# Weight loads, PSUM banks and transposes in other places: a decay attention and mixture-of-experts kernel

## The edit

Five places change. The broadcast reciprocals of chunks 2 and 3 ("ex") go to x's transpose bank and to the denominators' bank instead of the ring. The shared expert's loads get a semaphore for each kind, and are put between the last parts of `w_out`. Expert 1 is loaded from GpSimd's queue, the others from ScalarE's at every third unit. The turn of a unit's hidden values is issued inside the next gate product, behind its third product, and ScalarE takes the high half of the turned values ahead of the next silu. The gates of the last block's first two tiles, their stores, and the down and up products of the second last job change their order.

```diff
 def expand(n):
     pe.wait_ge(s["rden_s"], n + 1)
     for c in chunks:
-        if n < NB - 1:
+        if n == NB - 1:
+            ps = last_bank(c, "a_s", 0)
+        elif c < 2:
             items[(n, c, "ex")] = len(release)
             ps = bank(pe, "a_s", n * KC + c + 1)
+        elif c == 2:
+            turn_free()
+            turned.append((s["a_s"], n * KC + c + 1))
+            ps = turn[:, :, :].rearrange("p k q -> p (k q)")
         else:
-            ps = last_bank(c, "a_s", 0)
+            pe.wait_ge(s["den_max"], n + 1)
+            ps = ps_den
...
-def product(ps, a, w, n, start, stop):
+def product(ps, a, w, n, start, stop, inside=None):
     for q, (i, j, k) in enumerate(steps):
+        if q == 3 and inside is not None:
+            inside()
...
+# sum_heads: the bank of the denominators is free when chunk 3 is divided
-    pe.wait_ge(s["den_max"], n)
+    pe.wait_ge(s["a_s"], n * KC)
...
 # TensorE, units
             down_product(0, 0, shared_down(0), True, False, True)
-            gate(last)
...
-                gate_product(u + 1, t_next, t_next % 2, gate_w)
-                turn_hidden(u)
+                gate_product(u + 1, t_next, t_next % 2, gate_w, inside=lambda: turn_hidden(u))
                 up_product(u + 1, t_next % 2, up_w)
                 if u == 1:
-                    gate(last + 1)
+                    gate(last)
...
                 down_product(u, t, shared_down(half), half == 0, half == 1, t == 0)
+                if u == 1:
+                    gate(last + 1)
...
 # TensorE, jobs
-                if ahead >= 1:
+                if ahead == 2:
                     up_product(u + 1, 1 - b, up_w)
                 down_product(u, NT + r, ...)
+                if ahead == 1:
+                    up_product(u + 1, 1 - b, up_w)
...
 # SyncE
-for m in range(QKV_PARTS + 1, PARTS):
-    load_part(m)
-sp.wait_ge(s["over_0"], 1)
-for dst, src in loads:                 # gate, up, down of the shared expert
-    sp.dma_start(dst, src).then_inc(s["shared_in"], 16)
+load_shared(GATE_AT, sw_gate, "shared_g")
+load_part(QKV_PARTS + 1)
+load_shared(UP_AT, sw_up, "shared_u")
+load_part(QKV_PARTS + 2)
+sp.wait_ge(s["over_0"], 1)
+for h in range(HALVES):
+    load_shared_down(h)
+load_part(QKV_PARTS + 3)
...
 # GpSimd
-pool.memset(routed_raw[0:OVER, 1:E, DOWN_AT + (FC - 1) * D:EXPERT], 0.0).then_inc(s["over_0"], 1)
+pool.memset(routed_raw[0:OVER, 1, DOWN_AT + (FC - 1) * D:EXPERT], 0.0).then_inc(s["over_0"], 1)
+load_expert(pool, 1)
 ...                                    # constants of the routing
+pool.memset(routed_raw[0:OVER, 2:E, DOWN_AT + (FC - 1) * D:EXPERT], 0.0).then_inc(s["over_0"], 1)
...
 # ScalarE
 def square(m):
+    if m < SHARED_PIECES:
+        act.wait_ge(*((s["shared_g"], 16), (s["shared_u"], 16), (s["shared_d"], 16 * DOWN_DMAS))[kind])
     if m == 0:
-        act.wait_ge(s["shared_in"], 16 * SHARED_DMAS)
         act.wait_ge(s["over_0"], 1)
...
 for u in range(2, HALVES * NT):
+    upper_hidT(u)
     gate_silu(u + 1, ...)
-    upper_hidT(u)
-    for e in range(1, E):
-        if u == max(3 * (e - 1), 4):
+    for e in range(2, E):
+        if u == 3 * e - 1:
             load_expert(act, e)
```

More of the change, by code:

```diff
@@ L236, in preln_decay_attention_moe @@
         turn_h = psum("turn_h", [P, 4, P], stack=pm)
-        ps_g = psum("ps_g", [P, 512], stack=pm)
         psum("ps_free", [P, 512], stack=pm)
@@ L241, in preln_decay_attention_moe @@
         ps_rt = psum("ps_rt", [P, 512], stack=pm)
+        ps_g = psum("ps_g", [P, 512], stack=pm)
         ps_norm = psum("ps_norm", [P, 512], stack=pm)
@@ L249, in preln_decay_attention_moe @@
             al_s out_mm xr0 xr1 x2_s stat2 var2 veps2 rstd2_s shift2_s norm2_s hi2_s xn2_s xg0 xg1 gw_sq_s gw_mm gw_set
-            gw_h_s gw_l_s gate_mm logit_s x2_out0 x2_out1 xn2_out0 xn2_out1 pad_out cst_a cst_b shared_in
+            gw_h_s gw_l_s gate_mm logit_s x2_out0 x2_out1 xn2_out0 xn2_out1 pad_out cst_a cst_b shared_g shared_u shared_d
             over_0 w0 w1 w2 w3 w4 w5 w6 w7 square_s fold_s norm_mm max_s set_s upper_s split_s
@@ L259, in preln_decay_attention_moe @@
         ps_rank, ps_acc = ps_rt[:, 0:2 * P], ps_rt[:, 2 * P:2 * P + 3 * JW]
-        SHARED_DMAS = 2 + 2 * HALVES
+        DOWN_DMAS = 2 * HALVES
         FIRST_TABLE = 4
@@ L453, in sum_heads @@
                               start=True, stop=True, tile_position=(0, DH * cc)).then_inc(s["den_mm"], 1)
-            last_banks = [(turn[:, :, :].rearrange("p k q -> p (k q)"), None), (ring[2], 2), (ring[4], 4), (ring[1], 1)]
+            last_banks = [(turn[:, :, :].rearrange("p k q -> p (k q)"), None), (ring[1], 1), (ring[3], 3), (ring[0], 0)]
             def last_bank(c, freed_by, value):
@@ L520, in product, with gate_product @@
                 return ins
-            def gate_product(u, t, tb, w, first=False):
+            def gate_product(u, t, tb, w, first=False, inside=None):
                 pe.wait_ge(s[f"xin{tb}"], 8 * (t - tb) + 16)
@@ L525, in gate_product @@
                     pe.wait_ge(s["silu_s"], u)
-                product(ps_g[:, 0:F], x_halves(tb), w, KC, True, True).then_inc(s["g_mm"], 1)
+                product(ps_g[:, 0:F], x_halves(tb), w, KC, True, True, inside).then_inc(s["g_mm"], 1)
             def up_product(u, tb, w, first=False):
@@ L653, in _ @@
             pe.wait_ge(s["split_s"], SHARED_PIECES)
-            pe.wait_ge(*release[ring_use(0)])
+            pe.wait_ge(*release[ring_use(4)])
             gate_w, up_w = shared_unit(0)
             gate_product(0, 0, 0, gate_w, True)
-            pe.wait_ge(*release[ring_use(3)])
+            pe.wait_ge(*release[ring_use(2)])
             up_product(0, 0, up_w, True)
@@ L706, in job_step @@
                     gate_w, up_w = routed_unit(r + 1)
-                    gate_product(u + 1, NT + r + 1, 1 - b, gate_w)
-                turn_hidden(u)
-                if ahead >= 1:
+                    gate_product(u + 1, NT + r + 1, 1 - b, gate_w, inside=lambda: turn_hidden(u))
+                else:
+                    turn_hidden(u)
+                if ahead == 2:
                     up_product(u + 1, 1 - b, up_w)
@@ L786, in _, with load_shared, load_shared_down @@
             load_x(TPB + 1)
-            loads = [(shared[:, GAP + HALVES * at:GAP + HALVES * (at + GU)].rearrange("p (k f) -> p k f", f=HALVES * F),
-                      src.rearrange("(k p) f -> p k f", p=P)) for at, src in ((GATE_AT, sw_gate), (UP_AT, sw_up))]
-            for h in range(HALVES):
-                loads += down_parts(shared_raw[HALVES * 2 + h], sw_down[h * F:(h + 1) * F, :])
-            for m in range(QKV_PARTS + 1, PARTS):
-                load_part(m)
-            sp.wait_ge(s["over_0"], 1)
-            for dst, src in loads:
-                sp.dma_start(dst, src).then_inc(s["shared_in"], 16)
+            def load_shared(at, src, done):
+                sp.dma_start(shared[:, GAP + HALVES * at:GAP + HALVES * (at + GU)]
+                             .rearrange("p (k f) -> p k f", f=HALVES * F),
+                             src.rearrange("(k p) f -> p k f", p=P)).then_inc(s[done], 16)
+            def load_shared_down(h):
+                for dst, src in down_parts(shared_raw[HALVES * 2 + h], sw_down[h * F:(h + 1) * F, :]):
+                    sp.dma_start(dst, src).then_inc(s["shared_d"], 16)
+            load_shared(GATE_AT, sw_gate, "shared_g")
[3 more added lines that the diff above has]
+            sp.wait_ge(s["over_0"], 1)
+            for h in range(HALVES):
+                load_shared_down(h)
+            load_part(QKV_PARTS + 3)
             for n in range(NB + 2):
@@ L813, in _ @@
                     turn_tile(1)
[L814 to L817, removed]
+                if n == NB:
+                    store_tile((n - 1) * TPB)
+                    store_tile((n - 1) * TPB + 1)
+                    turn_rows((n - 1) * TPB)
+                    turn_rows((n - 1) * TPB + 1)
+                elif n:
+                    for j in (0, 1):
+                        if n < NB:
+                            store_tile((n - 1) * TPB + j)
+                            turn_rows((n - 1) * TPB + j)
                 if n == NB:
@@ L1059, in square @@
                     act.wait_ge(s[f"w{x}"], 16 * 4)
-                elif x == 0 and kind == 2:
-                    act.wait_ge(s["over_0"], 2)
+                elif x <= 1 and kind == 2:
+                    act.wait_ge(s["over_0"], 2 + x)
                 if m:
@@ L1187, in _ @@
                     gate_silu(u + 1, job_silu[:, 0:1])
-                upper_hidT(u)
-                for e in range(1, E):
-                    if u == max(3 * (e - 1), 4):
-                        act.wait_ge(s["over_0"], 3)
+                for e in range(2, E):
+                    if u == 3 * e - 1:
+                        act.wait_ge(s["over_0"], 4)
                         load_expert(act, e)
@@ L1315, in last_bank @@
             def last_bank(c):
```

(9 more changed lines are left out.)

## The computation

```python
x = x + attn(layernorm(x))          # x: (2, 1024, 512)
#   q, k, v = split(h @ w_qkv); q, k = elu(q) + 1, elu(k) + 1
#   run_kv, run_k = decayed running sums over time of k * v and k
#   out = (q * run_kv / max(sum_over_head(q * run_k), 1e-6)) @ w_out
x = x + moe(layernorm(x))           # 2048 tokens, 8 experts of width 352, top 2
#   scores = softmax(h @ gate_w); the two best experts and their scores
#   out = sum of the two: score * (silu(h @ w_gate[e]) * (h @ w_up[e])) @ w_down[e]
#         + (silu(h @ sw_gate) * (h @ sw_up)) @ sw_down        # width 704
```

## Where the time went without the edit

| | |
|---|---|
| TensorE (PE) busy | 658.3 us, 94% |
| VectorE (DVE) busy | 426.1 us, 61% |
| ScalarE (ACT) busy | 258.2 us, 37% |
| GpSimd (POOL) busy | 232.2 us, 33% |
| DMA moved | 86.89 MB, 123 GB/s |
| TensorE busy, 18 to 70 us | 42.19 of 52 us, clock 0.88 |
| TensorE busy, 70 to 122 us | 49.33 of 52 us, clock 0.97 |
| TensorE busy, 262 to 300 us | 33.38 of 38 us, clock 0.96 |
| TensorE busy, 460 to 690 us (jobs) | 228.69 of 230 us, clock 1.00 |
| 72 projection products in a row, in the chain of waits at 212 us | 16.92 us |
| last two scatters leave GpSimd | 689.31 and 694.65 us |

### Its profile

The page is one execution under the profiler, slowest core; times in us unless marked ns, Lnnn a source line. Parts: engine busy times, 40 slices in busy tenths (PEclk is TensorE's granted clock), DMA queues, the critical chain, the costliest instruction groups (busy, mean ns, idle before and its releaser), DMA issues.

```text
span 703.9 us, 11766 instructions
## 1 busy us (share of the span) xinstructions
PE 658.3 (94%) x3797; PEld 431.8 (61%) x3798; DVE 426.1 (61%) x746; ACT 258.2 (37%) x397; POOL 232.2 (33%) x269
## 2 busy tenths in 40 slices
PE   7968899989999989899999999999999999999992
PEld 7746577668767656465665565666566565656561
DVE  7746986998898854587777777633333333333331
ACT  5335353354452435246655765411111111111110
POOL 6300112133011335233542444234444444444421
PEclk9988999999999999999999999999999999999997
DMA  6560003433243596985765232457777777777753
GB/s 225 191 221 30 1 30 91 118 92 77 75 119 90 184 210 139 275 181 157 176 172 158 39 64 46 83 103 133 133 133 133 134 130 132 134 136 129 134 88 42
DMA packets 111236, 86.89 MB, mean 123 GB/s; under 512 B 79280, under 2 KB 86448, under 8 KB 111200
## 3 DMA queue, kind: packets, MB, share of 16 engines
q1 hardware_dynamic: 88848, 43.94, 25.4%
q0 software_dynamic: 12272, 27.34, 22.9%
q10 hardware_dynamic: 10080, 15.14, 7.3%
HBM read 44.45 MB, written 23.33 MB: 96 GB/s over the span
## 4 chain that ended last, share of the span: by engine, by line
PE 57%; DVE 7%; DMA 2%; issue 2%; ACT 1%; ACTq 1%; SPq 1%; POOL 0%; POOLq 0%; DVEq 0%
PE ps_y L518 18%; PE ps_g L518 16%; PE ps_u L518 16%; PE ring L391 4%; PE turn_h L538 3%; DVE routed L1433 1%; ACTq L373 1%; DMA xg_odd<-xn_hl 1%; PE ps_norm L403 1%; DMA out_dram<-y_job,job_tok 1%; DMA out_dram<-x 1%; DVE hid L1380 0%; DVE den L1313 0%; POOL squares L956 0%; ACT squares L1064 0%
## 5 line engine op out<-in xcount | busy, mean ns | idle before, releaser
L1373 DVE TENSOR_TENSOR hidT<-turn_h,hidT 128x384 f16<-128x384 f32 x71 | 39.5, 556 | 110.8 <-ACT hidT L1100 110.6
L949 POOL DMA_INDIRECT out_dram<-y_job,job_tok x39 | 61.9, 1586 | 110.9 <-DVE y_job L1718 98.1
L1096 ACT ACTIVATE silu<-ps_g,job_silu 128x352 f32<-128x352 f32 x39 | 21.6, 555 | 189.5 <-PE ps_g L518 189.5
L391 PE MATMUL ring<-xnT_h,wq_h 128*128 128x512 f32 x192 | 81.8, 426 | 9.0 <-DVE run_kv L1279 4.1
L518 PE MATMUL ps_y<-routed,hidT 128*128 x351 | 82.1, 379 | 1.3 <-DVE hidT L1373 1.3
L391 PE MATMUL ring<-xnT_h,wq_l 128*128 128x512 f32 x192 | 79.4, 413 | 0.0
L391 PE MATMUL ring<-xnT_l,wq_h 128*128 128x512 f32 x192 | 79.0, 411 | 0.0
L518 PE MATMUL ps_g<-routed,x_in 128*128 x468 | 76.4, 313 | 0.0
L518 PE MATMUL ps_u<-routed,x_in 128*128 x468 | 76.2, 313 | 0.0
L859 POOL TENSOR_SCALAR var_eps<-mean_var 128x1 f32<-128x1 f32 x32 | 12.0, 376 | 190.5 <-DVE mean_var L1359 100.5
L956 POOL TENSOR_TENSOR squares<-squares 128x704 bf16<-128x704 bf16 (+1 forms) x24 | 42.3, 1763 | 93.5 <-ACT squares L1064 93.5
(11 more groups left out here) (232 smaller groups left out, 1086.7 us busy)
## 6 DMA issues: line engine op xcount, KB each, us to landing
routed<-in_L_ffn_w_gate_dram ACTq DMA_DIRECT2D x7, 704.0 KB, 4.8
routed<-in_L_ffn_w_up_dram ACTq DMA_DIRECT2D x7, 704.0 KB, 8.0
x_res<-in_L_attn_x_dram SPq DMA_DIRECT2D x18, 256.0 KB, 3.3
out_dram<-x SPq DMA_DIRECT2D x16, 256.0 KB, 3.3
xn_scratch<-xn_hl SPq DMA_DIRECT2D x16, 256.0 KB, 2.4
out_dram<-y_job POOLq DMA_DIRECT2D x16, 256.0 KB, 4.1
x_in<-in_L_attn_x_dram SPq DMA_DIRECT2D x14, 256.0 KB, 2.7
routed<-in_L_ffn_w_down_dram ACTq DMA_DIRECT2D x7, 512.0 KB, 9.7
```

Of the source, the lines that this page charges most:

```text
L391: ins = pe.matmul(ps, a, b, start=(i == 0), stop=(i == len(steps) - 1))
L949: pool.indirect_dma_start(out[:, :], bass.IndirectOffsetOnAxis(job_tok[:, r:r + 1], 0), y_job[:, b, :], None, compute_op=ALU.add).then_inc ...
L1096: act.activation(silu[:, :], ps_g[:, 0:F], ACT.Silu, scale=by).then_inc(s["silu_s"], 1)
L1373: dve.tensor_tensor(hidT[:, 1], turn_h[:, 0:FC, :], hidT[:, 0], ALU.subtract).then_inc(s["hidT_s"], 1)
```

## Forecast, written ahead of the run

TensorE was taken to bound the kernel, 658.3 us busy of a 703.9 us span. Terms of 8.4 + 4.6 + 2.5 + 2.5 + 1 + 1.2 = 20.2 us were cut to 17 us: 687 us, range 681 to 694.

## On the chip

The kernel now needs 2.7% less time.

The kernel after takes 686.02 us against 704.3 us before, medians of four runs each; the ratio is 0.9732, with a 95% interval of 0.967 to 0.9795. One execution of the four took 1117.49 us at a granted clock of 0.556 and is left out of the ratio; the median of the other three is 684.72 us. The profiled execution took 684.72 us, with a span of 683.0 us against 703.9 us: 20.9 us less.

What follows compares the result with a forecast made beforehand.

Steps and rivals of the forecast that it cites:

- The stall and its wake of slow products: Before the first column norms: TensorE's 6.33 us wait and eleven slow products behind it (2.1 us) go, 8.4 us off.
- TensorE's next wait: At 59.8 us, behind the first column norms: 2.38 us, belongs to VectorE's order of work and stays.
- The ring of PSUM banks: Three waits for a ring bank, 4.1 us, go mostly; with VectorE 85 to 89% busy there, 2.5 us off.
- Expert 1's loads: Norms of expert 0's up weights: 3.41 us wait and slow down product behind go, 5.1 us less 0.5 us.
- The 0.5 us that I took off for GpSimd's later fold: Taken off the 5.1 us gain at expert 0's up weights, because GpSimd's fold comes later.
- The turns inside the gate product: Waits for the turned hidden, 4.9 us in all, shrink by about 2.5 us with transposes nine products earlier.
- The tail: At the kernel's end: the second last scatter leaves about 1.8 us sooner, the last one 1.2 us; 1.2 us counted.
- The gates of the last tiles: Their waits of about 2.4 us for transposed rows shrink; 1 us counted, since later gates also free those buffers later.
- stalls that reappear on VectorE: Over the whole kernel: removed stalls partly reappear on VectorE, so 17 us is forecast instead of the sum of 20.2 us.

## Looking back

### Why the prediction of 687 us was right, and which of its terms were not

The main cause of the measured gain is one stall early in the attention and its wake of slow products. ScalarE's first square waited for the whole shared expert, 4,224 KB that SyncE could not issue before 30.84 us, because the last part of `w_out` stood ahead of it in the queue and waited for its buffer. With only these loads spaced and given a semaphore for each kind, the kernel took 693.84 us against 704.82 us: 11 us, of 18.3 us for the whole change.

The gain by stage, as the traces before and after show it at the same instructions:

| stretch | gained, us | what carried it |
|---|---|---|
| up to the last block's spread reciprocals (237.08 to 221.89 us) | 15.2 | loads 9.95, banks 4.97, each seen alone |
| from there to expert 0's second norms | 0.6 | fewer waits for transposed rows, new waits of 0.75 and 0.36 us |
| the unit with those norms | 5.3 | expert 1's loads off ScalarE |
| the remaining units | 0.4 | |
| jobs and tail | -0.6 | 2.2 us of loop gaps gone, 2.0 us of waits for gathered rows, the tail given to the scatters |

- The stall and its wake of slow products, forecast at 8.4 us: with the loads alone the trace gains 9.95 us up to the mark of the table. The idle time brought 6.4 us and the slow products right behind it 2.4 us, 8.8 us together, so the term as it was meant came. The prediction let TensorE's next wait stand, 2.38 us for a tile's transposed values, with all behind it. That wait stayed to the hundredth, but the products behind it, at a granted clock of 0.66 before, ran at 1.00 with the loads alone and in the kernel after, 1.6 us more. That part is luck: the kernel after with only the last job's order put back has the same loads and the same wait, and 0.66 again behind it. The clock is one of two levels, 1.2 or 2.4 GHz: products 0.43 us apart at 0.51 before, 0.23 us apart at 1.00 after. The Trainium skill, page "TensorE: Matmul & The Clock Gate", section "Part 1: The HAM clock gate (the "warmup" mystery)", names the same two levels and calls the low one the state of an idle array. The traces agree in part: every fall of the clock in the eight profiled executions came during a wait of TensorE, within 1.6 us behind one, or after its last work, but the same waits of 2.38 and 1.96 us were followed by one in some executions and by none in others.
- ScalarE's wait for more than it needed was only the smaller part of the cause. With the semaphores split and the loads left in place the kernel took 701.57 us: the stall ahead of the norms was gone, but a tile of x queued behind the loads landed late, VectorE waited 7.2 us for it, and TensorE idled 3.56 us and ran slowly behind it. The earlier issue brought the larger part, 7.7 of the 11 us.
- The ring of PSUM banks, forecast at 2.5 us from three waits for a bank, 4.1 us in all: mis-sized. With the freed banks alone the kernel took 701.3 us, 3.5 us less, and 4.97 us less at the last block's reciprocals. I had subtracted for VectorE's load, and rightly: waits of 1.59, 0.61 and 0.96 us for x's transpose bank (the turn bank) appeared. What I left out were the seven and six products at half clock behind two of the waits that went; the six behind the wait of 1.96 us are absent in two of four executions that have this wait.
- Expert 1's loads, moved from ScalarE's queue to GpSimd's and forecast at 4.6 us: with them alone the kernel took 698.79 us, 6.0 us less by the medians; the unit concerned is 5.28 us shorter. The 0.5 us that I took off for GpSimd's later fold were a new wait of 0.17 us in the kernel after. ScalarE had spent 7.5 us issuing eight transfers ahead of a square. The Trainium skill, page "DMA: Bandwidth & Descriptors", section "Issuing engines are not separate DMA queues", says that starting transfers from several engines saves only the time of the issuing sequencer; the trace agrees: without those 7.5 us ahead of the square, the 3.41 us wait is gone.
- The turns inside the gate product, forecast at 2.5 us: this step failed. It said that the waits for the turned hidden shrink when the transposes come nine products earlier. They were 4.9 us before and 5.2 us after, and with the turns alone put back the units ran at the same pace. The releaser in the row was VectorE's low half of the turned values. In three of the six waits a split of an expert's weights ahead of it in VectorE's own queue made it late, with the high half done 3 us before; in a fourth, of 1.21 us, it was work on the routing tables. The turns did bring 2.2 us that the prediction does not have, in the gaps of the job loop, and two waits for gathered rows, 2.0 us, took them back in the profiled execution.
- The tail, forecast at 1.2 us: this step failed too. It said that the second last scatter leaves earlier when its values are earlier. The last four scatters take 16.3 us before, after, and in the kernel after with only this order put back, since each can leave only when the one before has landed.
- The gates of the last tiles, forecast at 1 us: their waits for transposed rows fell from 2.4 to 0.1 us, but new waits of 0.75 and 0.36 us stand in the same stretch, which gained 0.6 us in all.

The sum of 20.2 us was thus near the 20.9 us of the span in part by luck: two terms of 3.7 us in all did not come as forecast, and three came out 4.7 us larger together (1.55 + 2.47 + 0.68), about 3 us of it slow products behind short waits, which come in some executions only. The forecast took off 3 us for stalls that reappear on VectorE; longer waits for the turn bank (1.8 us more than before) appeared, and 2.0 us of waits for gathered rows, which are not VectorE's.

### What to carry to other kernels

Price a stall with the slow products behind it, and give those behind the next short waits a range, since they come in some executions only (1.6 us here). Look at what the issuing queue itself waits for: a load blocked at the head of a queue holds everything behind it, here 4,224 KB and then a tile of x. When a row names an engine as releaser, read what that engine did just before: an input that comes earlier helps only where the engine was waiting for it. At the end of a kernel find what the last transfers wait for before reordering the work that feeds them.

### What the runs showed that I had not expected

- The same wait is followed by slow products in one execution and not in another. The wait of 2.38 us had 0.66 of the clock behind it before and in the kernel after with the last job's order put back, and 1.00 in the kernel with the loads alone and in the kernel after; with the loads alone a wait of 1.64 us was followed by seven slow products, and one of 1.96 us in the same execution by none. What decides this stays open.
- The start of every second job, where the loop jumps, costs TensorE's weight loads about 0.47 us and the products 0.15 us, 18 or 19 times in each kernel with the turn between the products. With the turn inside it is seen once, for 0.30 us, in one of two kernels, and in the other only at the two waits for gathered rows. The turned hidden is then ready 1.9 us ahead of its product instead of 0.3 us, so TensorE's queue can run ahead over the jump; that reason is argued, not shown.
- At 5.85 us a job the chain of gathers, transposes and scatters may be near its limit, which is argued and not shown: the kernel after waited twice for gathered rows, 2.0 us in all, while the kernel with the last job's order put back, with the same loop, did not wait.
